# Attention stage of a two-layer block: shared exponentials and a split chunk sum in the back half, two recurrences in place of one double-width one in the front half

## Chip, cores and metric

One Trainium2 chip, one core. The metric is the device time of one execution in microseconds. The kernel before was run three times: 2640.01, 2651.15 and 2665.25 us, median 2651.15.

## The reference

Two layers on `x` of shape (8, 512, 128). Only the attention of the first layer is touched. For each of 8 sequences of 512 tokens, with 16 heads of 8 channels, it computes (heads and batch left out of the indices):

```
q, k, v = x Wq, x Wk, x Wv          q, k with an RMS norm per head
w = silu(short convolution of x wA wB), normalised per head
beta = 2 sigmoid(x beta_w);  G = cumsum(log_sigmoid(x g_w + g_b))
L = I + strictly_lower(w w^T) * beta;    A = L^-1 strictly_lower(w k^T)
S = q k^T - lower(q w^T) (beta A)
P = softmax over j <= i of (S * scale + G_i - G_j);    o = P v;    y = o Wo
```

The triangular solve is the costly part. After the attention come a routed mixture of 16 experts, a second layer with a state-space mixer, and a spiking network; they are not touched.

## The kernel before, in words

**Stages.** `layer0_attention` runs nine stages with a barrier between them (`started`, `over`, `go`). Each sequence has a front half and a back half. The first stage is the front of sequence 0 alone. Seven stages, a loop on each engine, run the back of sequence b beside the front of sequence b+1. The last stage runs the back of sequence 7 beside the routing of the experts. Front and back share the four compute engines; on each engine one string of letters (`ORDER`, for the last stage `ORDER_END`) says piece by piece whose turn it is, and `weave` lays the pieces down so. Every engine executes its queue in that order and waits on semaphores. `b` is a piece of the back, `f` of the front, `r` of the routing. In the first stage there is only the program's own order.

**Front.** Norm, projections, short convolution and gates fill banks 0 to 3 of PSUM. Tokens are cut into 32 chunks of 16. The solve within a chunk is a recurrence over the distance d = 1 to 15 on arrays of 32(16-d) columns. In each step VectorE makes products `tU` (L742) and `tX` (L747), TensorE sums them per head (L992 and L998), VectorE scales the sums to `yU` (L761) and `yX` (L765), and GpSimd subtracts them from `K0` (L397) and `X2` (L402). `X2` holds two arrays side by side, the queries and the weights: `tX`, `yX` and the subtraction take both in one instruction of 2 x 32(16-d) columns; TensorE runs two matmuls under one wait. Beside them each step has a product `tS` (L730) and its sum (L983) for the scores within the chunk. At the end come transposes (L1007, L1012) and the transition matrices: four rounds of matmuls (L1023, L1028), copied out by VectorE (L778), each round waiting for the copies of the one before.

**Back.** It works in banks 4 to 7. Chunk transitions are composed (L1070 to L1097). The maxima of the scores are found: TensorE makes 40 score tiles (L1117, L1127, L1121), VectorE reduces each (L811). The maxima are combined (L817), turned into three bf16 parts (L824 to L836), and subtracted from the scores within the chunk, `Sdt` (L840). ScalarE takes the exponential of `Sdt` in place (L569); TensorE transposes it (L1146); ScalarE copies the transposes to `Pd` (L573). VectorE multiplies the turned maxima by a row mask into `aux_m` (L845) and sums the row of `Sdt` (L850, `own`).

**Distances.** For each of 16 distances TensorE spreads a row of `Pd` over a bank (L1157), VectorE multiplies it with the values `vown` (L866), and GpSimd adds the product to `oi` (L422 for distance 0, L429 for the other 15). Two product buffers and three banks (`LANES` = 3) limit how far one runs ahead of the other.

**Scores.** 40 jobs of 128 x 512 scores, in 14 groups of three (the last of one). For each job TensorE writes a bf16 part (L1172), which waits for the exponential that last used that bank, then fp32 parts (L1181 or L1184); ScalarE takes one exponential per job from PSUM (L580); TensorE multiplies with the values into bank 7 (L1196). After each of the four query blocks VectorE copies bank 7 out (L856, `raws`). At the end TensorE turns the four blocks (L1215) and adds `oi` (L1220), and the tail is: totals (L879), reciprocal (L883), scaling (L888), transposes (L1226), copy (L583), output projection (L1231), gate (L894), residual (L901).

Of the kernel before, what the change touches and what calls it, by code (L numbers as in the profile page):

```python
# [14 lines left out]
G4 = 4  # L15
# [105 lines left out]
def load_small(nc, dram, w, label):  # L121

    loaded = nc.alloc_semaphore(label + "_small")
    with nc.Block() as block:

        @block.sync
        def _(sp):
# [6 lines left out]
    'pe': ('bbbbbbbbfbbfbbbbbbbbbbbffbbfbbbffbbbbbbbfbbbbbbbbbfbfbbbfbbbbbffbbbbbbfbbbbbfbbbbbfbbbbbbbbbbffbbbbf'  # L134
           'bbbbbfbffbfbffbbbbbbbbfbfbbfbffbbfbfbfbbbfbbbbffbbfbbbbbbfbfbbffbbbbbbbbbbbfbfbbbbbbfffbbfbbfbbbbbbb'
           'bbbffbfbbbbbbffbffbbbbbbffbbbbbbbfbbbbbbfbbbbbbbbbfbbbbbbbbfbbbbbbbbbfbb'),
    've': ('fbfbfbbbbbbbfffffbfffbffffbffffbbbbfffbbbbffffbbbbfffbbbbfbbbbffbbbbfbbbbffbbbbffbbbbfbbbbfbfbfbfbbf'
           'bbfbfbffffbfbbfbbfbbffbffbfbfbfbfbfbfbfbffffffffffffbfffffffbfffffffffffffffffffbffffffffffffbbbbbbb'
           'bbfffbb'),
    'act': ('bfbfbfbfbffbbbbfbfffbbbbffbfbffbffbfbbbbbbbbbbbbbbbfbfbbbbb'),  # L140
    'po': ('bbbbbbbfffffffffbffffbbbbbfbfbbbfbfbbbbfbfbffffffffffffff'),
# [4 lines left out]
    'pe': ('brbbbbbrbbbbrrbbbbrbbbbrbrbbbbbbbbbbrbrrbbrbbrbbrbbbbbbbbrbbrrbbbbbbrbbbbrbrbbbbbbbbbbbbbbbbbbbbbbbb'  # L146
           'bbbbbrrbrbbbbrbbbbbrbrbbbbbbbbbbbrbbbrrbbbbbbrbbbbbrbbbrbbbbbbbbbbbbbrbbbbbrrbbbbbbbbrbbbbbrbrbbbbbb'
           'bbbbbbbbbrbbbbbbrrbbbbbbbbrbbbbbrbrrbbbbbbbbbbbbbbbbbb'),
    've': ('rrbrrbrbbbbrrrrrrbrrrrrrrrrrrrrbbrrrrrbrrbrrrrbrrrrrrrrrrrrrrrrrrbrrrbrbbbbbbrrrrrrrrrrbbbbrrrrrrrrb'
           'bbbrrbbbbrrbbbbrbbbbrbbbbrbbbbrbbbbbbbbbbbrbbrrrrbrrrbrbrrbrrbrbrrbrbrbrrbrbrrrrbbrbbbrrrrrrrrrrrrrr'  # L150
           'rrrrbrrrrrrrrbrrrrrrrrrrrrrrrrrrrrrrrrrbrrrrrrrrrrrrrrrrrrrrrrrrrbbbbbbbbbbb'),
    'act': ('brrbbrrbrbrbbbrbbbbrrbrrbbrrbbbrbbbrrrrrrrbrrrrrbbrrrrrrbrrbbrbrrbrrbrrbrbbrrbrrbrrbrrbbb'),
    'po': ('bbbbbbbrrrrrrrrrrrrrrrrrrrrrrrrrrrrrrrrrrrrrrrrrrrrrrrrbbbbbbbbbbbbrrrbbbbbrrrrrrrrrrrrrrrrrrrrrrrrr'
           'rrrrrrrrrrrrrrrrrrrrrrrrrrrrrrrrrrrrr'),
# [39 lines left out]
def layer0_attention(nc, ps, xs, cst, wts, mods, dram, hrows, R):  # L194

    ctx = ExitStack()
    with ctx:
# [19 lines left out]
        NB, LANES = 128 // C, 3  # L217
# [21 lines left out]
        def in_steps(ap):  # L239
# [21 lines left out]
        Pd = Sdt[:, :, :].rearrange("p t e -> p (t e)").rearrange("p (a t) -> p a t", a=2)  # L261
# [3 lines left out]
        oi, pv = prep[:, 6 * T:7 * T], prep[:, 7 * T:9 * T].rearrange("p (a t) -> p a t", a=2)  # L265
# [26 lines left out]
        GROUPS = [range(n, min(n + LANES, NJ)) for n in range(0, NJ, LANES)]  # L292
# [11 lines left out]
        e_tU, e_tX, e_pU, e_pX = ev("tU", C - 1), ev("tX", C - 1), ev("pU", C - 1), ev("pX", C - 1)  # L304
        e_yU, e_yX, e_uU, e_uX = ev("yU", C - 1), ev("yX", C - 1), ev("uU", C - 1), ev("uX", C - 1)
# [15 lines left out]
        e_rep, e_mulv, e_oi = ev("rep", C), ev("mulv", C), ev("oi", C)  # L321
# [51 lines left out]
        def _(po):  # L373
# [6 lines left out]
            def front(over_back):  # L380
# [9 lines left out]
                for d in range(1, C):  # L390
# [8 lines left out]
                    x = X2[:, :, :].rearrange("p a (c s) -> p a c s", s=C)[:, :, :, right]  # L399
                    yield  # L400
                    po.wait_ge(*e_yX(d - 1))
                    nc.gpsimd.tensor_tensor(x, x, yX[:, :, 0:n].rearrange("p a (c s) -> p a c s", c=NC),  # L402
                                            ALU.subtract).then_inc(e_uX.sem, 1)
            def back():
# [18 lines left out]
                for d in range(1, C):  # L423
                    n = NC * (C - d)
                    yield
                    po.wait_ge(*e_mulv(d))
# [28 lines left out]
        def _(act):  # L455
# [70 lines left out]
            def back():  # L526
                for n in range(1, NB):
                    if n == 6:
                        yield
                        act.wait_ge(*e_auxp())  # L530
                        nc.scalar.activation(aux_l[:, :], ps[:, 7, :], ACT.Identity, bias=con("one_rows")).then_inc(e_auxl.sem, 1)
                        yield
                        act.wait_ge(*e_auxl())
                        for r in range(4):
                            nc.scalar.activation(aux_g[:, r, :], aux_l[:, :], ACT.Copy,
                                                 scale=con("row_of4")[:, r:r + 1]).then_inc(e_auxg.sem, 1)
# [67 lines left out]
        def _(ve):  # L604
# [17 lines left out]
            def front(tiles, over_back):  # L622
# [110 lines left out]
                for d in range(1, C):  # L733
# [11 lines left out]
                    if d >= 2:  # L745
                        ve.wait_ge(*e_uX(d - 2))
# [1819 lines left out]
```

## Time and profile before

| | us |
|---|---|
| median of 3 runs | 2651.15 |
| lowest, highest | 2640.01, 2665.25 |
| the profiled execution, its own time | 2658.67 |
| its span, first to last instruction | 2656.7 |
| mean granted TensorE clock of it | 0.813 |

The span is what the views below measure; 2.0 us of the execution lie around it. PE is TensorE's matmuls, PEld its weight loads, DVE VectorE, ACT ScalarE, POOL GpSimd. The granted clock is in shares of full speed: 1.0 is 2.4 GHz, 0.5 is 1.2 GHz.

### The profile page before, as it was taken

How to read it: one execution, taken by the hardware profiler on the slowest of the kernel's cores; microseconds unless marked ns; L12 is line 12 of the kernel's file. 1: busy time of each engine (PE TensorE's matmuls, PEld its weight loads, DVE VectorE, ACT ScalarE, POOL GpSimd, SP SyncE). 2: the span in 40 equal slices, each digit the busy share in tenths (PEclk: the TensorE clock that was granted, in tenths of full speed). 3: DMA queues.
4: the chain of work that ended last, by engine and by line, in shares of the span. 5: the costliest groups of instructions: out<-in, count | busy, mean ns of one | idle time of the engine just before them, and what ended most of it. 6: DMA issues, size and time to landing. Idle time of an engine off the chain costs nothing. (4 is left out here: it accounts for less than half of the span.)

```text
span 2656.7 us, 42480 instructions
## 1 busy us (share of the span) xinstructions
PE 2156.0 (81%) x15738; PEld 1382.6 (52%) x15738; DVE 1548.3 (58%) x3173; ACT 853.4 (32%) x1866; POOL 974.0 (37%) x940
## 2 busy tenths in 40 slices
PE   2568898798898798798898898889299992578885
PEld 2145455356356356356356356556199991243443
DVE  4547827826836836826836834653353332688996
ACT  0103033033033033033023022222056661567683
POOL 0232502501511511511421422555355555876221
PEclk8678878878878888879878878555599995788997
DMA  3101101100200200200200200101422221110000
GB/s 110 32 1 41 41 1 32 50 1 10 72 1 10 72 1 10 72 1 7 75 1 5 77 1 23 39 23 38 182 70 71 71 70 65 41 38 26 9 9 12
DMA packets 137043, 100.43 MB, mean 38 GB/s; under 512 B 14802, under 2 KB 127635, under 8 KB 136723
## 3 DMA queue, kind: packets, MB, share of 16 engines
q1 hardware_dynamic: 128658, 80.92, 10.1%
q0 software_dynamic: 8192, 16.79, 2.0%
q8 instruction: 140, 2.29, 0.4%
q14 instruction: 53, 0.43, 0.1%
HBM read 36.90 MB, written 56.62 MB: 35 GB/s over the span
## 5 line engine op out<-in xcount | busy, mean ns | idle before, releaser
L580 ACT ACTIVATE a_prep<-ps 128x512 f32<-128x512 f32 x320 | 168.6, 598 | 494.0 <-PE ps L1181 348.0
L397 POOL TENSOR_TENSOR a_K<-a_K,a_yU 128x480 f32<-128x480 f32 (+14 forms) x120 | 83.6, 697 | 371.1 <-DVE a_yU L761 371.1
L811 DVE TENSOR_REDUCE a_mpart<-ps 128x4 f32<-128x512 f32 x320 | 198.5, 682 | 35.3 <-PE ps L1121 28.3
L1718 ACT ACTIVATE b_hid<-ps,b_stage 128x128 f32<-128x128 f32 x576 | 164.7, 368 | 139.9 <-PE ps L1823 139.9
L998 PE MATMUL ps<-a_txy,cst 128*128 128x480 f32 (+14 forms) x480 | 178.8, 506 | 35.1 <-DVE a_txy L747 34.9
L402 POOL TENSOR_TENSOR a_X<-a_X,a_txy 128x960 f32<-128x960 f32 (+14 forms) x120 | 153.6, 1280 | 133.1 <-DVE a_txy L765 132.0
L1702 POOL COPY b_stage<-b_w 128x1028 f32 x144 | 150.2, 1044 | 128.5 <-PE ps L1832 128.5
L778 DVE TENSOR_TENSOR a_mats<-ps,cst 128x512 f32<-128x512 f32 x112 | 69.9, 684 | 153.9 <-PE ps L1028 153.5
L1967 POOL DMA_INDIRECT c_got<-rows_y,packed x128 | 142.7, 1115 | 39.0 <-issue 35.9
L1823 PE MATMUL ps<-b_hTp,b_stage 128*128 128x128 f32 x1152 | 153.9, 277 | 0.0
L1832 PE MATMUL ps<-b_stage,b_hid 128*128 128x128 f32 x1152 | 152.9, 276 | 0.3 <-ACT b_hid L1718 0.3
L998 PEld LDWEIGHTS ps<-a_txy,cst 128*128 128x128 f32 x480 | 98.7, 240 | 104.1 <-DVE a_txy L747 56.7
L1823 PEld LDWEIGHTS ps<-b_hTp,b_stage 128*128 128x128 f32 x1152 | 141.7, 194 | 0.0
L1832 PEld LDWEIGHTS ps<-b_stage,b_hid 128*128 128x128 f32 x1152 | 141.0, 193 | 0.5 <-ACT b_hid L1718 0.5
L992 PE MATMUL ps<-a_tU,cst 128*128 128x480 f32 (+14 forms) x240 | 105.7, 530 | 43.4 <-DVE a_tU L742 41.1
L1396 POOL DMA_INDIRECT rows_h<-a_tS,r_slot x112 | 109.5, 977 | 84.6 <-issue 49.8
L765 DVE TENSOR_TENSOR a_txy<-a_wf,ps 128x960 f32<-128x960 f32 (+14 forms) x120 | 82.3, 686 | 98.6 <-PE ps L998 98.5
L1196 PE MATMUL ps<-a_prep,a_values 128*32 128x128 f32 x2560 | 132.5, 351 | 1.0 <-DVE a_shared L856 0.9
L1117 PE MATMUL ps<-a_aux_g,a_g_hotb 24*128 24x512 bf16 (+1 forms) x320 | 96.5, 428 | 40.6 <-DVE a_mpart L811 35.7
L747 DVE TENSOR_TENSOR a_txy<-a_bw,a_X 128x960 f32<-128x960 f32 (+14 forms) x120 | 90.0, 750 | 56.2 <-POOL a_X L402 56.2
L405 POOL COPY a_vown<-a_vf 128x512 f32<-128x512 f32 x8 | 4.9, 610 | 319.4 <-SPq L359 277.7
L1196 PEld LDWEIGHTS ps<-a_prep,a_values 128*32 128x32 f32 x2560 | 81.5, 136 | 73.5 <-issue 55.5
(456 smaller groups left out, 4773.0 us busy)
## 6 DMA issues: line engine op xcount, KB each, us to landing
rows_h<-a_blank SPq DMA_DIRECT2D x66, 512.0 KB, 6.3
b_hrow<-rows_h SPq DMA_DIRECT2D x144, 64.0 KB, 1.7
rows_y<-b_orow SPq DMA_DIRECT2D x144, 64.0 KB, 1.5
b_w<-in_wexp SPq DMA_DIRECT2D x16, 514.0 KB, 10.6
gate<-p_gates SPq DMA_DIRECT2D x4, 512.0 KB, 4.0
c_got<-rows_y,packed POOLq DMA_INDIRECT x128, 2.5
out<-xs SPq DMA_DIRECT2D x8, 256.0 KB, 2.3
cst<-in_const SPq DMA_DIRECT2D x1, 1865.5 KB, 8.4
```

Source lines behind the costliest of these rows:

```text
L402: nc.gpsimd.tensor_tensor(x, x, yX[:, :, 0:n].rearrange("p a (c s) -> p a c s", c=NC), ALU.subtract).then_inc(e_uX.sem, 1)
L580: nc.scalar.activation(Pt[:, n % (2 * LANES), :], ps[:, 4 + n % LANES, :], ACT.Exp).then_inc(e_exp.sem, 1)
L811: nc.vector.tensor_reduce(mpart[:, i, j, 4 * g:4 * g + 4], ps[:, 4 + n % 4, :].rearrange("p (r j) -> p r j", r=4), AX.X, ALU.max).then_inc ...
L992: mm(ps[:, 0, 0:n], con("block8"), tU[:, 0:n], start=True, stop=True).then_inc(e_pU.sem, 1)
L998: last = mm(ps[:, 1 + a, 0:n], con("block8"), tX[:, a, 0:n], start=True, stop=True)
L1196: last = mm(ps[32 * r:32 * r + 32, 7, 128 * g:128 * g + 128], vflat[:, v0:v0 + 32], Pt[:, n % (2 * LANES), 128 * r:128 * r + 128], start=j ...
L1396: nc.gpsimd.indirect_dma_start(hrows, bass.IndirectOffsetOnAxis(R.slot[:, n, k:k + 1], 0), R.htok[:, b % 2, t, :], None).then_inc(R.e_sent ...
L1702: nc.gpsimd.tensor_copy(stage[:, p % 3, :], we[:, bass.ds(e, 1), :]).then_inc(e_stage.sem, 1)
L1718: last = nc.scalar.activation(hid[:, p % 2, f, :], ps[:, p % 2, 128 * f:128 * f + 128], ACT.Gelu, bias=stage[:, p % 3, AT_B1 + f:AT_B1 + f ...
L1823: last = mm(ps[:, q % 2, 128 * f:128 * f + 128], stage[:, q % 3, 128 * f:128 * f + 128], hTp[:, q % 2, :], start=True, stop=True, skip_gro ...
L1832: last = mm(ps[:, 4 + r % 2, 0:D], hid[:, r % 2, f, :], stage[:, r % 3, F + D * f:F + D * f + D], start=f == 0, stop=f == NF - 1, skip_gro ...
L1967: nc.gpsimd.indirect_dma_start(got[:, b % 2, k, t, :], None, yrows, bass.IndirectOffsetOnAxis(R.packed[:, n, k:k + 1], 0))\
```

## The change

It has two parts, and new order strings for all engines (not shown; where the prediction needs them it tells them in words).

Front: the double-width `tX`, its sum, `yX` and the subtraction become two of each, one on the queries and one on the weights, with waits of their own:

```diff
@@ VectorE, in each step d
-  nc.vector.tensor_tensor(by_chunk2(tX[:, :, 0:n]), both(bw, left),
-                          X2 as "p a c s" [:, :, :, right], ALU.mult).then_inc(e_tX.sem, 1)
+  for a in range(2):
+      yield
+      if d >= 2:
+          ve.wait_ge(*e_uX(2 * d - 4 + a))
+      nc.vector.tensor_tensor(by_chunk(tX[:, a, 0:n]), chunks(bw[:, :])[:, :, left],
+                              chunks(X2[:, a, :])[:, :, right], ALU.mult).then_inc(e_tX.sem, 1)
...
```

Back, in order of the program:

```diff
@@ buffers
+  NB, LANES, DEPTH, NEAR = 128 // C, 3, 3, C // 2
+  DISTANCES = [d for i in range(NEAR) for d in (i, NEAR + i)]      # 0, 8, 1, 9, ... 7, 15
-  Pd = Sdt, seen as [128, 2, T]
+  Pd = shared[:, 7 * T:9 * T].rearrange("p (a t) -> p a t", a=2)
+  pv with three buffers;  far = prep[:, 10 * T:10 * T + NC * (C - NEAR)]
-  GROUPS = [range(n, min(n + LANES, NJ)) for n in range(0, NJ, LANES)]
+  GROUPS = [range(n, n + LANES) for n in range(0, NJ - 4, LANES)] + [range(NJ - 4, NJ - 2), range(NJ - 2, NJ)]
@@ ScalarE
-  exp of Sdt in place; copy of its transposes to Pd (after own)
+  nc.scalar.activation(Pd, ps[:, 5:7, :], ACT.Exp)                 # TensorE transposes Sdt before the exp
+  for r in range(4):                                               # was on VectorE
+      nc.scalar.activation(aux_m[:, r, :], ps[:, 7, :], ACT.Copy, scale=con("row_of4")[:, r:r + 1])
+  nc.scalar.activation(Sdt[:, :, :], Sdt[:, :, :], ACT.Exp)        # for own alone
-      for n in group:
-          nc.scalar.activation(Pt[:, n % (2 * LANES), :], ps[:, 4 + n % LANES, :], ACT.Exp)
+      nc.scalar.activation(Pt[:, at:at + width, :], ps[:, 4:4 + width, :], ACT.Exp)
@@ VectorE
+  products in the order of DISTANCES; after each pair
+      nc.vector.tensor_tensor(far[:, :, i:], far[:, :, i:], slot(NEAR + i, 2), ALU.add)   # i = 1 to 7
+  own after the distances, then raw_outputs(0), then
+  nc.vector.tensor_tensor(chunks(oi)[:, :, NEAR:], chunks(oi)[:, :, NEAR:], far, ALU.add)
@@ GpSimd
-  for d in range(1, C):        # adds to oi
+  for d in range(1, NEAR):
@@ TensorE
   def scores(k, group):
-      if n >= LANES: pe.wait_ge(*e_exp(n - LANES))
+      if k and lane == 0: pe.wait_ge(*e_exp(GROUPS[k - 1][-1]))
+  def turned_sum(i): the four turns and the oi sum of block i; block 2 runs before the
+      values of the group before the last, blocks 0 and 1 after the last values, then block 3
```

Buffers of the routing in the last stage move with it (`gate`, `hsq` and `part` lie elsewhere), and the second ScalarE pass over the row masks of the maxima is cut in two pieces.

## Rows read from the trace of the kernel before

The windows view has, behind stretch and length, the busy time and count of PE, PEld, DVE, ACT and POOL, then the granted clock.

**Rows 1.** Windows: the first stage, a slow and a quick loop stage.
```profile
71.00:206.00 135.00, 84.51 (x282) 40.94 (x282) 68.06 (x124) 12.27 (x22) 33.96 (x33) 0.69 0.06 16
...
408.00:610.00 202.00, 182.19 (x1488) 107.46 (x1486) 122.59 (x215) 50.22 (x98) 56.55 (x57) 0.82 0.09 27
...
811.00:1013.00 202.00, 175.11 (x1494) 104.70 (x1495) 124.16 (x225) 50.23 (x98) 60.88 (x64) 0.86 0.10 28
```
**Rows 2.** Windows in one loop stage: to the maxima, to the scores, scores, tail.
```profile
406.30:489.70 83.40, 71.99 (x526) 41.99 (x526) 64.17 (x101) 24.64 (x52) 21.25 (x17) 0.85 0.23 65
489.70:526.20 36.50, 28.73 (x89) 16.63 (x89) 31.64 (x53) 2.07 (x2) 26.97 (x27) 0.84 0.00 0
526.20:600.40 74.20, 73.95 (x800) 42.52 (x801) 21.20 (x51) 22.93 (x43) 9.98 (x18) 0.75 0.01 1
600.40:611.60 11.20, 7.93 (x79) 6.76 (x77) 7.04 (x18) 0.59 (x1) 0.12 (x1) 0.97 0.01 3
```
**Rows 3.** VectorE's timeline from the combined maxima to the first product (start, us, operation).
```profile
489.66 0.70 DVE L817 TENSOR_REDUCE a_mrow<-a_mpart 128x64 f32<-128x320 f32 x1
...
497.86 2.71 DVE L845 TENSOR_SCALAR a_aux_g<-ps,cst 128x512 bf16<-128x512 f32 x4
...
501.29 1.85 DVE L850 TENSOR_REDUCE a_mres<-a_Sdt 128x64 f32<-128x1024 f32 x1
...
505.02 1.82 DVE L742 TENSOR_TENSOR a_tU<-a_wf,a_K 128x320 f32<-128x320 f32 x1 [0.18 <-POOL a_K L397]
506.77 0.68 DVE L866 TENSOR_TENSOR a_prep<-ps,a_vown 128x512 f32<-128x512 f32 x1
```
**Rows 4.** Groups of instructions in the same stage: line, count, busy us, mean ns, idle before.
```profile
L811 DVE TENSOR_REDUCE a_mpart<-ps 128x4 f32<-128x512 f32 x40 | 24.8, 682 | 3.2 <-PE ps L1121 2.4 <-PE ps L1127 0.7
L998 PE MATMUL ps<-a_txy,cst 128*128 128x480 f32 (+14 forms) x60 | 22.5, 510 | 3.0 <-DVE a_txy L747 3.0
L992 PE MATMUL ps<-a_tU,cst 128*128 128x480 f32 (+14 forms) x30 | 13.4, 539 | 4.9 <-DVE a_tU L742 4.6 <-issue 0.3
L983 PE MATMUL ps<-a_tS,cst 128*128 128x480 f32 (+14 forms) x30 | 12.6, 509 | 0.7 <-DVE a_tS L730 0.7
L742 DVE TENSOR_TENSOR a_tU<-a_wf,a_K 128x480 f32<-128x480 f32 (+14 forms) x15 | 9.7, 649 | 0.6 <-POOL a_K L397 0.6
L866 DVE TENSOR_TENSOR a_prep<-ps,a_vown 128x512 f32<-128x512 f32 (+15 forms) x16 | 6.9, 433 | 1.0 <-POOL a_prep L429 1.0
...
L573 ACT COPY a_Sdt<-ps 128x1024 f32<-128x1024 f32 x1 | 1.0, 1012 | 5.2 <-DVE a_mres L850 5.2
```
**Rows 5.** Timeline: one group's three exponentials, and TensorE's next load behind the first.
```profile
542.99 1.58 ACT L580 ACTIVATE a_prep<-ps 128x512 f32<-128x512 f32 x3 [2.98 <-PE ps L1184]
543.65 0.09 PEld L1172 LDWEIGHTS ps<-a_aux_g,a_aux_l 32*128 32x128 bf16 x1 [0.20 <-ACT a_prep L580]
```
**Rows 6.** Groups in the first stage, 71 to 206 us.
```profile
L402 POOL TENSOR_TENSOR a_X<-a_X,a_txy 128x960 f32<-128x960 f32 (+14 forms) x15 | 19.7, 1317 | 16.1 <-DVE a_txy L765 16.1
L747 DVE TENSOR_TENSOR a_txy<-a_bw,a_X 128x960 f32<-128x960 f32 (+14 forms) x15 | 10.4, 694 | 16.5 <-POOL a_X L402 16.5
L397 POOL TENSOR_TENSOR a_K<-a_K,a_yU 128x480 f32<-128x480 f32 (+14 forms) x15 | 10.4, 693 | 25.6 <-DVE a_yU L761 25.6
L742 DVE TENSOR_TENSOR a_tU<-a_wf,a_K 128x480 f32<-128x480 f32 (+14 forms) x15 | 6.3, 420 | 0.0
```
**Rows 7.** The stage's tail: the last copies of matrices.
```profile
599.57 1.89 DVE L778 TENSOR_TENSOR a_mats<-ps,cst 128x512 f32<-128x512 f32 x3 [2.99 <-PE ps L1028]
```
**Rows 8.** A window in the last stage, from the combined maxima to the scores.
```profile
1725.00:1761.00 36.00, 25.82 (x97) 18.18 (x97) 25.73 (x76) 5.74 (x10) 19.38 (x23) 0.64 0.02 5
```
**Rows 9.** Timeline: the last instructions of the last stage.
```profile
1862.83 0.96 POOL L1396 DMA_INDIRECT rows_h<-a_tS,r_slot  x1 [0.30 <-issue]
1863.25 0.69 DVE L901 TENSOR_TENSOR xs<-xs,a_prep 128x512 f32<-128x512 f32 x1
```
**Rows 10.** A window late in the scores of the same loop stage.
```profile
557.00:573.00 16.00, 16.00 (x143) 10.09 (x144) 1.61 (x8) 3.93 (x8) 1.39 (x4) 0.50 0.00 1
```

More of the change, by code:

```diff
@@ L526, in back, with parts @@
             def back():
-                for n in range(1, NB):
[L528 to L536, printed above, removed]
+                def parts(two):
+                    yield
+                    act.wait_ge(*e_auxl())
+                    for r in two:
+                        nc.scalar.activation(aux_g[:, r, :], aux_l[:, :], ACT.Copy,
+                                             scale=con("row_of4")[:, r:r + 1]).then_inc(e_auxg.sem, 1)
+                for n in range(1, NB):
                     yield
@@ L578, in back @@
                         act.wait_ge(*e_pv(GROUPS[k - 2][-1]))
[L579 to L580 removed]
+                    at, width = LANES * (k % 2), len(group)
+                    nc.scalar.activation(Pt[:, at:at + width, :], ps[:, 4:4 + width, :], ACT.Exp).then_inc(e_exp.sem, width)
                 yield
@@ L836, in back, with raw_outputs, weighted, slot @@
                 nc.vector.tensor_tensor(mt[:, :, :, 8:12], res, mt[:, :, :, 4:8], ALU.subtract).then_inc(e_msp.sem, 1)
-                yield
-                ve.wait_ge(*e_mback())
-                sdt = Sdt[:, :, :].rearrange("p t (e h) -> p t e h", h=H)
-                nc.vector.tensor_tensor(sdt, sdt, ps[:, 7, 0:64].rearrange("p (t h) -> p t h", h=H).unsqueeze(2)
-                                        .broadcast_to([128, NT, 16, H]), ALU.subtract).then_inc(e_pdx.sem, 1)
-                yield
-                ve.wait_ge(*e_mT())
-                for r in range(4):
-                    nc.vector.tensor_scalar(aux_m[:, r, :], ps[:, 4, :], con("row_of4")[:, r:r + 1], None,
-                                            ALU.mult).then_inc(e_auxm.sem, 1)
+                def raw_outputs(i):
+                    yield
+                    ve.wait_ge(*e_pv(ENDS[i]))
+                    nc.vector.tensor_copy(raws[i], ps[:, 7, :]).then_inc(e_raw.sem, 1)
+                def weighted(p, out):
+                    d = DISTANCES[p]
+                    yield
+                    ve.wait_ge(*e_rep(p))
+                    nc.vector.tensor_tensor(out, ps[:, 4 + p % LANES, 0:NC * (C - d)].rearrange("p (c s) -> p c s", c=NC),
+                                            chunks(vown[:, :])[:, :, 0:C - d], ALU.mult).then_inc(e_mulv.sem, 1)
+                def slot(d, i):
+                    return pv[:, i, 0:NC * (C - d)].rearrange("p (c s) -> p c s", c=NC)
+                def add_far(i):
+                    yield
+                    ve.wait_ge(*e_mulv(2 * i + 1))
+                    if i >= 2:
+                        ve.wait_ge(*e_far(i - 2))
+                    nc.vector.tensor_tensor(far[:, :, i:], far[:, :, i:], slot(NEAR + i, 2), ALU.add).then_inc(e_far.sem, 1)
+                for i in range(NEAR):
+                    if over_front and i == 0:
+                        ve.wait_ge(*e_gdec())
+                    if i >= 2:
+                        ve.wait_ge(*e_oi(i - 2))
+                    yield from weighted(2 * i, slot(i, i % 2))
+                    if i >= 2:
+                        yield from add_far(i - 1)
+                    if i >= 2:
+                        ve.wait_ge(*e_far(i - 2))
+                    yield from weighted(2 * i + 1, slot(NEAR + i, 2) if i else far)
+                yield from add_far(NEAR - 1)
                 yield
@@ L875, in back @@
                 ve.wait_ge(*e_own())
-                for i in range(NT):
+                for n, i in enumerate((2, 0, 1, 3)):
                     yield
-                    ve.wait_ge(*e_osum(i))
+                    ve.wait_ge(*e_osum(n))
                     nc.vector.tensor_tensor(total[:, i, :], own[:, i, :], turned[i][:, :, DH], ALU.add)\
@@ L1136, in back @@
                 yield
-                pe.wait_ge(*e_msp())
-                for t in range(NT):
-                    last = mm(ps[:, 4, 128 * t:128 * t + 128], mtok[:, t, :], swapb[:, :], start=True, stop=True,
-                              skip_group_check=True)
-                last.then_inc(e_mT.sem, 1)
-                yield
-                pe.wait_ge(*e_pdt())
+                pe.wait_ge(*e_pdx())
                 for half in range(2):
@@ L1186, in scores, with values @@
                     last.then_inc(e_x.sem, len(group))
-                def values(n):
+                def values(n, at):
                     i, g, j = JOBS[n]
```

218 lines of the change are left out of this document (110 added, 108 removed).

## The prediction

> **What bounds the kernel now.** I read the windows view first, by stage. A loop stage takes 202 us, and seven of them are over half of the span; TensorE is busy for 175 to 182 us of one [rows 1]. The first stage, a front alone, takes 135 us with TensorE busy for 84.5: there it is a chain of waits, not an engine, that sets the time [rows 1].
>
> Then the same view inside one loop stage [rows 2]. The reader is to see four regimes. To the combined maxima (83.4 us) TensorE idles for 11.4 us: the groups view has 24.8 us of VectorE reductions there [rows 4], with the front's products between them, all in one queue. From the maxima to the first score job (36.5 us) it idles for 7.8 us, while VectorE (31.6) and GpSimd (27.0) are nearly full. In the scores (74.2 us) TensorE is busy for 73.95 us: it alone sets the time. In the tail (11.2 us) it idles for 3.3 us. So the stage is some 180 us of TensorE work and some 22 us of holes. An edit to VectorE, ScalarE or GpSimd pays only as far as it fills a hole; work of TensorE that is pushed out of an earlier stretch into the scores is paid there in full. The change removes no matmul.
>
> **One loop stage, part by part.** I sum for the stage of 205 us that the rows show.
>
> To the combined maxima. In the new order strings the first reduction stands behind the whole first step of the recurrence, and VectorE does the rest of step 4 ahead of the combined maxima, not behind them: four instructions at L742's mean of 0.65 us [rows 4] are 2.6 us. The split adds VectorE's fixed cost: in the first stage 15 short products at L742 take 6.3 us and 15 double ones at L747 take 10.4 [rows 6], so two short for one double cost (2 x 6.3 - 10.4)/15 = 0.15 us; six to eight of them stand here, 1 us. The new strings place the front's projections a little earlier; I take 0.6 us back. Sum +3.0; bounds -2 (the front waits less and its holes fill) and +6 (none is covered).
>
> From the maxima to the first product, 17 us before (489.66 to 506.77) [rows 3]. The change takes `aux_m` (2.71 us) and `own` (1.85 us) out of VectorE's queue ahead of the first product [rows 3], and one pass over 1024 columns (the copy, 1.01 us [rows 4]) out of the chain, since the exponential of the transposes writes `Pd` itself. Late next is the recurrence step that still stands between: its queries' product waits for GpSimd. `aux_m` becomes four ScalarE passes; ScalarE was idle for 5.2 us before its copy [rows 4], and the first score job comes 12 us later, so they cost nothing; without that cover, 2.7 us. Sum -5.6; bounds -3 and -8.
>
> Distances, 19.4 us before (506.77 to 526.20) [rows 2, 3]. Of the 15 additions on GpSimd 8 go, and VectorE gets 7 short ones and one into `oi` later. In the new strings distances 9 and up run with no front piece between them. VectorE's queue then holds 16 products, 6.9 us [rows 4]; 7 additions of 224 down to 32 columns, which no row shows: between 0 and the 0.42 us mean of L742 in the first stage, whose mean width is 256 [rows 6]. I take 0.3 each as their mean width is 128, 2.1 us. With them stand nine front pieces, 4.3 us at 0.42 to 0.50. An addition reads two SBUF operands while GpSimd reads as well, and the trace shows what that does: L742 took 1.82 us for 320 columns beside a GpSimd subtraction [rows 3], where its 15 sizes average 0.42 us in the first stage [rows 6]. I add 1.0 us. 14.3 for 19.4: -5.1; bounds -8 and 0. So the first score job comes 3.0 - 5.6 - 5.1 = -7.7 us: it is earlier by that.
>
> But the front is behind by then. Before, step 8 was through; now step 7 is under way. A step costs TensorE (22.5 + 13.4 + 12.6)/15 = 3.2 us [rows 4]; 1.2 steps move into the stretch where TensorE sets the time: +3.8 (bounds 0, if the recurrence was late anyway, and +5.5).
>
> Wide exponentials. Three passes at once take 1.58 us [rows 5]; a pass over 1536 columns is in no row. A third of the three is 0.53 us for 512 columns, and 1024 took 1.01 [rows 4]; another 0.48 gives 1.49, and I see no reason for much above 1.58. ScalarE isn't the bound. What changes is the wait: before, TensorE's next load followed 0.66 us after the first exponential began (542.99 to 543.65) [rows 5]; now it waits for all, some 1.6 us. TensorE has the values of the group before and a front piece to lay into the gap, and at half clock they fill it. I take 0.14 us for each of 14 groups: +2.0. Bounds: 0, and 14 x 0.95 = 13.3 if nothing covers.
>
> Tail. Three of four turned sums leave the end, but the matrices come later now: their rounds wait for VectorE's copies (1.89 us for three [rows 7]), and the last output copy and the totals share that queue. +1.5; bounds -1.5 (the turned sums gain and the rounds hide) and +5.
>
> Sum of a loop stage: -7.7 + 3.8 + 2.0 + 1.5 = -0.4; seven give -2.8.
>
> **First stage.** It has no back to hide in. In each step GpSimd's double subtraction follows the scaling and VectorE waits for it 16.5 us in all [rows 6]. Split, the second half of it runs beside VectorE's next products: 19.7 - 10.4 = 9.3 us leave the chain. Of the 16.1 us in which GpSimd waited for the scaling [rows 6], a share is the second matmul, which now overlaps as well; I take 5. VectorE pays 2 x 2.2 us. Sum -10; bounds 0 (two-operand products and GpSimd's subtractions now block each other in every step) and -18.
>
> **Last stage.** The same 5.6 us leave the chain and GpSimd's far additions go, in a stretch where TensorE idles for 10.2 of 36 us [rows 8]. Against it: the last scatter ends at 1863.79, within 0.2 us of the residual's end [rows 9], so GpSimd's queue is as late as the tail, though it waits on routing pieces that ride in the same queues. I take -7; bounds 0 and -10.2.
>
> **Sum.** -2.8 - 10 - 7 = -20. The profiled execution took 2658.67 us and would take 2639; it stands 7.5 above the median, and from the median of 2651.15 it is 2631.
>
> **The Trainium skill against the trace, twice.** The page "SBUF — State Buffer", section "Who interferes with whom", says that a VectorE instruction with two SBUF inputs contends with a GpSimd one that reads SBUF. The trace agrees (1.82 us for 0.42). It speaks against far additions on VectorE and against the split; what it would do is rival C. The page "TensorE: Matmul & The Clock Gate", Part 1, says that activity releases the clock's throttle. Here the granted clock was 0.50 for 16 us in which TensorE was busy for all 16 [rows 10], so filling holes need not win the clock back. By the rule it would, and that is rival A's second half.
>
> **Rivals.**
> A. The holes close as meant. The added TensorE waits in scores and tail are covered by front pieces; 3.5 us of them vanish, and a fuller queue keeps the clock nearer to the quick stage's 0.86, which with 175.1 us of TensorE work instead of 182.2 [rows 1] is worth up to 7 us a stage, of which I give 2. A stage gains 0.4 + 3.5 + 2 = 6: 2651 - 42 - 10 - 7 = 2592. For it: 22 us of holes. Against: the half clock under a full queue.
> B. Slower: the wide exponential is TensorE's new stall. Place: the first load of each score group. Price: 0.65 us in place of 0.14, 7 us a stage and 7 in the last. 2631 + 49 + 7 = 2687. It decides from 0.3 us a group on, where 8 x 14 x 0.18 eats the 20 us. For it: TensorE is 99.7% busy there, any stall counts. Against: the group's values and a front piece lie between.
> C. The two engines lock each other out. A stage gets 15 more two-operand products and 8 additions on VectorE, beside GpSimd pieces that are now halves back to back. A loop stage already loses 9.7 - 6.3 = 3.4 us on L742 alone [rows 4, 6]; I price another 3 us a stage and half of the first stage's gain: 2631 + 21 + 5 = 2657, no change.
>
> **How the numbers follow.** Forecast 0.42 (2631, own range 2611 to 2651), A 0.27, B 0.17, C 0.14. About 1% is what a measurement of this kernel tells from no change: 2624.6 and 2677.7. The forecast's range lies one third below the first: faster 0.14 + 0.27 = 0.41; same 0.28 + 0.14 = 0.42; slower 0.17. The range reaches from 2576, past A's 2592, to 2685, just short of B's middle: the loop stage's bounds of 8 us either way, seven times, make it so wide.
>
> **What would show it.** Loop stages within 2 us of 202 and the first near 125; the first score job 5 to 10 us earlier after a stage's start, and the scores 5 to 8 us longer; VectorE's first product some 11 us after the combined maxima; wide exponentials near 1.5 us; far additions under 0.4 us alone and above that beside GpSimd. Idle of TensorE ahead of L1172 above 4 us a stage would be B; loop stages under 197 us, A; L742 and the far additions with over 6 us of excess, C. I am wrong in kind if the first stage doesn't shorten, or if the stretch to the combined maxima, which I have growing, shrinks by several us.

## The result, and the profile after

The kernel after takes 2526.5 us (median of 10 runs, 2513.5 to 2539.6), the one before 2657.6 in the same session: ratio 0.952, interval 0.948 to 0.955. Forecast were 2631 us and a range down to 2576, so the time lies below both. The profiled executions span 2522.9 and 2656.7 us.

The windows view by stage, columns as ahead of [rows 1], for the kernel after: the first stage, three loop stages, then all seven.
```profile
70.90:193.20 122.30, 76.91 (x283) 39.39 (x284) 82.77 (x155) 12.27 (x22) 36.79 (x49) 0.72 0.06 18
193.20:378.10 184.90, 161.76 (x1488) 96.48 (x1487) 130.59 (x253) 51.40 (x76) 56.45 (x68) 0.92 0.11 30
378.10:569.30 191.20, 169.19 (x1488) 100.39 (x1488) 130.33 (x253) 51.31 (x76) 56.58 (x68) 0.87 0.10 29
569.30:756.80 187.50, 164.56 (x1488) 97.23 (x1488) 130.68 (x254) 51.41 (x76) 56.58 (x68) 0.90 0.10 30
...
193.10:1511.10 1318.00, 1155.73 (x10416) 686.08 (x10417) 913.64 (x1771) 359.43 (x532) 395.86 (x469) 0.90 0.10 29
```
The same view of the kernel before, its seven loop stages together.
```profile
206.20:1621.70 1415.50, 1254.05 (x10417) 741.73 (x10418) 865.72 (x1533) 351.56 (x686) 408.19 (x421) 0.83 0.10 27
```
The two long rows are the result in short. The seven stages are 97.5 us shorter. TensorE executes the same number of matmuls in 98.3 us less, and idles for 162.3 us where it idled for 161.5. No hole has closed on balance; the matmuls have become faster, at a mean granted clock of 0.90 for 0.83. The rest of the 133.8 us: the first stage 13.1, the last 20.9 (256.9 to 236.0), what follows 2.3.

The windows view inside one loop stage of the kernel after, cut at the same four marks as [rows 2].
```profile
378.10:469.00 90.90, 79.03 (x534) 43.96 (x534) 68.78 (x112) 25.18 (x52) 23.74 (x21) 0.82 0.21 59
469.00:495.30 26.30, 21.89 (x69) 12.89 (x69) 22.90 (x49) 4.39 (x6) 18.57 (x19) 0.78 0.00 1
495.30:555.70 60.40, 58.96 (x794) 36.34 (x793) 29.17 (x73) 21.15 (x17) 14.19 (x28) 0.94 0.01 2
555.70:569.30 13.60, 9.31 (x97) 7.20 (x96) 9.47 (x22) 0.59 (x1) 0.08 (x1) 1.00 0.01 2
```
Against [rows 2]: +7.5, -10.2, -13.8, +2.4. The third row is the surprise. TensorE idles there for 1.4 us, more than before (0.25), and the stretch is 13.8 us shorter.

Means of these stretches over the first six loop stages, worked out from the windows of each stage at the same marks. Each line is one profiled execution of a kernel; the names are those of the experiments below.
```
us: to maxima | to 1st product | distances | scores (granted clock) | tail | stage
before           82.8 | 16.9 | 19.7 | 70.7 (0.79) | 11.5 | 201.7
after            89.1 | 10.7 | 14.9 | 60.8 (0.94) | 13.6 | 189.1
before_newplaces 92.2 | 17.2 | 21.2 | 64.8 (0.87) | 13.5 | 208.9
after_oldplaces  84.7 | 15.6 | 21.1 | 87.3 (0.72) | 10.4 | 219.1
narrow_exp       88.0 | 10.7 | 14.9 | 60.6 (0.95) | 13.6 | 187.8
double_x         90.4 |  9.3 | 13.4 | 64.6 (0.90) | 13.6 | 191.4
before_wide_f32  81.3 | 16.9 | 21.7 | 73.3 (0.95) | 11.5 | 204.8
before_wide_bf16 83.1 | 17.1 | 19.9 | 69.7 (0.86) | 11.5 | 201.2
before_wide_late 82.3 | 16.9 | 19.8 | 72.2 (0.89) | 11.5 | 202.8
before_wide_early 82.6 | 17.1 | 20.5 | 76.9 (0.77) | 11.5 | 208.5
aux_m_ve         87.5 | 13.3 | 14.3 | 59.6 (0.96) | 13.6 | 188.3
far_pool         87.7 | 10.7 | 15.7 | 59.2 (0.97) | 13.6 | 186.9
after_wide_bf16  89.2 | 10.7 | 15.1 | 62.8 (0.97) | 13.6 | 191.4
after_oldend     89.0 | 10.7 | 15.2 | 60.4 (0.94) | 13.6 | 188.9
after_wide_end   87.3 | 10.7 | 15.1 | 59.5 (0.96) | 13.6 | 186.1
```
The last two differ from `after` in the last stage alone, so their loops show what one and the same code does from one execution to the next: 3 us of spread in a stage, 1.4 in the scores. A smaller difference between two lines says nothing.

**Where the clock was lost before.** Windows of the kernel before through the scores of [rows 2]: the last interval at half clock is the middle one.
```profile
526.20:552.90 26.70, 26.53 (x336) 15.65 (x340) 11.30 (x27) 8.38 (x17) 7.64 (x12) 0.94 0.01 1
552.90:587.10 34.20, 34.20 (x269) 19.42 (x261) 4.10 (x15) 10.46 (x21) 2.34 (x6) 0.50 0.01 1
587.10:600.40 13.30, 13.21 (x207) 7.46 (x204) 5.80 (x10) 4.09 (x8) 0.00 (x0) 1.00 0.01 1
```
Groups of TensorE in the middle one, then in the last.
```profile
L1196 PE MATMUL ps<-a_prep,a_values 128*32 128x128 f32 x144 | 9.1, 413 | 0.0
...
L1184 PE MATMUL ps<-a_shared,a_Kx 32*128 32x512 f32 x10 | 6.1, 1088 | 0.0
```
```profile
L1196 PE MATMUL ps<-a_prep,a_values 128*32 128x128 f32 x84 | 3.4, 283 | 0.0
L1184 PE MATMUL ps<-a_shared,a_Kx 32*128 32x512 f32 x14 | 3.3, 587 | 0.0
```
A score matmul of 512 columns takes 1.09 us at the lower level (1.2 GHz) and 0.59 at the upper (2.4 GHz), one of the values 0.41 and 0.28. For 34 us TensorE did not idle at all and stood at the lower one. What ran there: score matmuls with 32 rows, value matmuls with 32 columns, and of the front the last steps of the recurrence, which are short, and eight transposes of 128 columns (L1007, L1012). The recurrence's full-width matmuls (128 rows by 128 columns of weights: L983, L992 and L998) take 8.95 of the first 26.7 us. In the 34.2 us after that they are 24 instructions with 32 to 128 moving columns, 7.25 us at half clock, and the last stands 21 us in. So full-width matmuls are not absent there: they are few and short. The clock is back when the matrices are built (L1023, 512 columns at full width). Three of the seven loop stages look like this, with scores of 73.9 us. In the other four the clock comes back for some 7 us in the middle, half clock lasts 24 us instead of 34, and the scores take 67.9 to 69.5 us.

L998 alone in the first two of these windows, and its counterpart L1020 after, in the first two thirds of the scores.
```profile
526.20:552.90 26.70, 3.36 (x16) 2.39 (x16) 0.94 0.01 1
552.90:587.10 34.20, 3.35 (x12) 2.78 (x12) 0.50 0.01 1
```
```profile
495.30:522.00 26.70, 4.05 (x11) 2.15 (x10) 0.94 0.01 2
522.00:544.00 22.00, 4.89 (x24) 3.75 (x24) 0.92 0.01 1
```
After, the front arrives a step later, its longer steps stand among the score groups, the last five are bunched, and the matrices and one turned sum follow at once: with L1005 and L1014 it takes 8.1 of 26.7 us and then 9.9 of 22.0. Half clock is left for 7 us of the 60. This was my second theory, **F**: the full-width matmuls of the front between the score groups hold the clock; narrow ones let it fall though TensorE is busy. **H** is its opposite: half clock answers too much work. The experiments began with three others: P (the places of the pieces, by the order strings), W (the wait of the wide exponential gives TensorE rests) and S (the split).

Of before_newend one of the slower executions was profiled (scores of 76.0 us in a loop that is that of before), so only its last stage is read.

### The profile page after: what moved, and what is told of

The parts are those of the page before. It is cut to its first block and busy times, and to the rows that moved or that the text cites. A ratio compares the mean times of both kernels' runs of the same rounds, so it can differ in the third digit from the quotient of the medians.

```text
span 2522.9 us, 42719 instructions
## 1 busy us (share of the span) xinstructions
PE 2028.3 (80%) x15738; PEld 1311.0 (52%) x15738; DVE 1610.8 (64%) x3445; ACT 861.9 (34%) x1690; POOL 955.9 (38%) x996
## 5 line engine op out<-in xcount | busy, mean ns | idle before, releaser
L591 ACT ACTIVATE a_prep<-ps 128x1536 f32<-128x1536 f32 (+1 forms) x112 | 155.7, 1391 | 382.0 <-PE ps L1201 237.0
L405 POOL TENSOR_TENSOR a_X<-a_X,a_txy 128x480 f32<-128x480 f32 (+14 forms) x240 | 177.7, 754 | 120.3 <-DVE a_txy L771 119.3
L1020 PE MATMUL ps<-a_txy,cst 128*128 128x480 f32 (+14 forms) x480 | 175.2, 477 | 8.9 <-DVE a_txy L753 8.6
L771 DVE TENSOR_TENSOR a_txy<-a_wf,ps 128x480 f32<-128x480 f32 (+14 forms) x240 | 97.6, 418 | 88.9 <-PE ps L1020 86.7
L753 DVE TENSOR_TENSOR a_txy<-a_bw,a_X 128x480 f32<-128x480 f32 (+14 forms) x240 | 142.5, 616 | 10.5 <-POOL a_X L405 10.5
L1138 PE MATMUL ps<-a_aux_g,a_g_hotb 24*128 24x512 bf16 (+1 forms) x320 | 109.5, 454 | 31.7 <-DVE a_mpart L817 30.3
L1020 PEld LDWEIGHTS ps<-a_txy,cst 128*128 128x128 f32 x480 | 85.4, 219 | 69.3 <-DVE a_txy L753 36.3
L1014 PE MATMUL ps<-a_tU,cst 128*128 128x480 f32 (+14 forms) x240 | 94.8, 480 | 29.9 <-DVE a_tU L747 29.0
L1816 DVE COPY b_hTp<-ps 128x128 f32<-128x128 f32 x144 | 41.9, 291 | 119.5 <-PE ps L1845 103.4
L1216 PE MATMUL ps<-a_prep,a_values 128*32 128x128 f32 x2560 | 111.2, 298 | 0.6 <-ACT a_prep L591 0.6
L2385 PE MATMUL ps<-c_num,s_wbd 128*128 128x512 f32 x128 | 70.6, 635 | 43.7 <-DVE c_num L2277 33.2
```

The lines of the kernel that those rows point to most:

```text
L405: nc.gpsimd.tensor_tensor(x, x, yX[:, a, 0:n].rearrange("p (c s) -> p c s", c=NC), ALU.subtract).then_inc(e_uX.sem, 1)
L591: nc.scalar.activation(Pt[:, at:at + width, :], ps[:, 4:4 + width, :], ACT.Exp).then_inc(e_exp.sem, width)
L753: nc.vector.tensor_tensor(by_chunk(tX[:, a, 0:n]), chunks(bw[:, :])[:, :, left], chunks(X2[:, a, :])[:, :, right], ALU.mult).then_inc(e_tX ...
L1020: mm(ps[:, 1 + a, 0:n], con("block8"), tX[:, a, 0:n], start=True, stop=True).then_inc(e_pX.sem, 1)
L1216: last = mm(ps[32 * r:32 * r + 32, 7, 128 * g:128 * g + 128], vflat[:, v0:v0 + 32], Pt[:, at, 128 * r:128 * r + 128], start=j == i and g = ...
```

## The experiments

**Places exchanged.** Both kernels with the loop's order strings of the other, each piece put where its counterpart stands.
```
-    'pe': ('bbbbbbbbfbbfbbbb...
+    'pe': 'bbbbbfbbbfbffbff...      (ve, act, po likewise; nothing else)
```


> The code of before, its loop's four order strings replaced by ones that put each piece where its counterpart stands in the kernel after. Theory P (the places of the front's pieces win the clock back in the scores; the parts of the change are not needed for it): the scores fall from 70.7 us to about 61, their granted clock rises from 0.79 to above 0.90, the time is 0.97 to 0.98 of before. Theory W (the one wait per group of a wide exponential does it): the clock in the scores stays at or below 0.83, ratio 0.995 to 1.01. Theory S (the split does it): as W.

> The code of after, its loop's order strings replaced by ones that put each piece where its counterpart stood before. Theory P: the scores go back to 70 us or more at a clock near 0.8, ratio 0.975 to 0.985 (what is left is the first and last stage and the shorter chain). Theories W and S: the scores stay near 61 us at a clock above 0.9, ratio 0.95 to 0.96.

Measured: 1.021 (1.015 to 1.027) and 1.038 (1.031 to 1.044). Windows of the scores in one stage each: before's code with the new places, then after's code with the old.
```profile
543.20:608.90 65.70, 64.08 (x782) 37.91 (x782) 20.93 (x53) 22.72 (x43) 11.65 (x17) 0.86 0.01 1
```
```profile
533.40:621.20 87.80, 80.41 (x808) 47.22 (x808) 27.14 (x69) 21.31 (x17) 10.20 (x23) 0.71 0.01 1
```
With before's code the new places alone shorten the scores by 5.9 us and lift their clock to 0.87; with after's code the old places take it down to 0.72, and add waits of 7 us. The first has neither W nor S and wins clock, the second has both and loses it: neither can be the cause alone. P's own figures are met in part (64.8 us at 0.87 for 61 above 0.90). And both times are worse than I expected: the new places cost before's code 9.4 us ahead of the maxima, 1.5 in the distances and 2.0 in the tail. So the places pay only with the shorter back that the change brings, and the back's parts only with their places. (The mapping is mine; a better one for either code may exist.)

**Narrow exponentials.** After, with one exponential for each bank.
```
-  nc.scalar.activation(Pt[:, at:at + width, :], ps[:, 4:4 + width, :], ACT.Exp)
+  for lane in range(len(group)):
+      nc.scalar.activation(Pt[:, at + lane, :], ps[:, 4 + lane, :], ACT.Exp)
-  if k and lane == 0: pe.wait_ge(*e_exp(GROUPS[k - 1][-1]))
+  if k: pe.wait_ge(*e_exp(GROUPS[k - 1][lane]))
...
```


> The kernel after, with one exponential per job (512 columns) and each first load of a bank waiting for that bank alone, as before. Theory W: TensorE has no rest between groups, the clock in the scores falls to about 0.8 and they take about 70 us, ratio 0.975 to 0.985. Theory P: the clock stays above 0.9; the scores lose at most the 1.4 us in which TensorE idles there, ratio 0.948 to 0.955. My own rival B (the wide exponential costs TensorE time) would show as 0.94 to 0.948.

Measured: 0.954 (0.949 to 0.960); scores 60.6 us at 0.95. W is refuted, and so is my rival B: 60.6 for 60.8, the wide exponential costs the scores nothing that shows beside the spread of 1.4. It gains nothing either. ScalarE's groups in one stage, wide (after) and narrow:
```profile
L591 ACT ACTIVATE a_prep<-ps 128x1536 f32<-128x1536 f32 (+1 forms) x14 | 19.5, 1391 | 48.3 <-PE ps L1201 30.6 <-PE ps L1204 17.7
```
```profile
L592 ACT ACTIVATE a_prep<-ps 128x512 f32<-128x512 f32 x40 | 21.1, 598 | 47.4 <-PE ps L1202 30.5 <-PE ps L1205 16.9
```
It saves ScalarE 1.6 us a stage, in 48 us of idling.

**Double X.** After, with queries and weights in one instruction again.
```
-  for a in range(2): ... tX[:, a, 0:n] ... then_inc(e_tX.sem, 1)
+  ... tX[:, :, 0:n] ... then_inc(e_tX.sem, 2)       (yX, uX and the matmuls likewise)
```


> The kernel after, with the queries' and weights' products, matmuls and subtractions again as one double instruction each, in the first one's place; the second one's place is empty. Theory S (the split wins the clock): the scores go back to about 70 us, ratio 0.98 or more. Theories P and W: the loop stages move by under 2 us each, the first stage goes back from 122 to about 132 to 135 us, ratio 0.954 to 0.962.

Measured: 0.968 (0.962 to 0.974), between what S and what P and W gave. Its first stage takes 140.0 us for 122.3, where I had 132 to 135. Groups of that stage, after, then double: the two products around GpSimd's subtraction.
```profile
L753 DVE TENSOR_TENSOR a_txy<-a_bw,a_X 128x480 f32<-128x480 f32 (+14 forms) x30 | 18.6, 655 | 0.5 <-POOL a_X L405 0.5
...
L771 DVE TENSOR_TENSOR a_txy<-a_wf,ps 128x480 f32<-128x480 f32 (+14 forms) x30 | 11.8, 415 | 3.1 <-PE ps L1020 3.0
```
```profile
L758 DVE TENSOR_TENSOR a_txy<-a_bw,a_X 128x960 f32<-128x960 f32 (+14 forms) x15 | 10.4, 693 | 17.1 <-POOL a_X L404 17.1
L777 DVE TENSOR_TENSOR a_txy<-a_wf,ps 128x960 f32<-128x960 f32 (+14 forms) x15 | 10.4, 690 | 18.7 <-PE ps L1027 18.7
```
The split takes 32.2 us of waits (17.1 + 18.7 against 0.5 + 3.1) out of VectorE's queue and adds 9.6 us of work to these two lines. In the loop a stage is longer by 2.3 us and the scores by 3.8 (64.6 at 0.90). One profile can't tell 2.3 from the spread, but the medians agree: 2560.1 us is 33.6 above after, the first stage has 17.7 of that, and the rest is again 2.3 for each of seven stages. S has a share, not the whole.

**More full-width work.** The kernel before, with one matmul that computes nothing: the load behind it overwrites its bank.
```
   if n == group[0]:
+      mm(ps[:, 4 + n % LANES, :], con("block8"), vown[:, :], start=True, stop=True)
   bf16: mm(..., identb[:, :], aux_l[:, :], ...)
```


> The kernel before, with one more matmul ahead of the first load of each score group, in the same bank, which that load then overwrites: 128 rows by 128 columns of weights, 512 f32 columns moving (14 a stage, 0.6 us each at the upper clock, 8.4 us of pure extra work a stage). Theory F (it is the front's full-width matmuls between the score groups that hold the clock up; narrow score and value matmuls alone let it fall though TensorE is busy): the granted clock of the scores rises from 0.79 to above 0.90, the scores stay within 4 us of their 70.7 us although work was added, the last stage's scores (91.2 us at 0.54) fall below 82; ratio 0.98 to 1.00. Theory H (half clock is the answer to too much work, so more work makes it worse): clock at or below 0.79, scores at 79 us or more, ratio 1.03 or more.

> The same with bf16 operands (128 x 128 identity, 512 columns of a bf16 tile; 14 a stage, 0.25 us each, 3.5 us a stage). Theory F, if full width alone does it: clock of the scores above 0.87, scores at 66 to 70 us, ratio 0.97 to 0.99. Theory F, if it takes the long f32 matmuls of the front: clock near 0.80, scores at 73 to 75, ratio 1.00 to 1.01. Theory H: clock below 0.79, ratio above 1.01.

Measured: 1.004 (1.001 to 1.007) and 0.988 (0.981 to 0.995). One added matmul in the timeline (an f32 one is two instructions), the scores of one stage, and the added line alone in them (27 of 28 instructions; the first stands just ahead), all of the f32 run.
```profile
548.18 1.12 PE L1172 MATMUL ps<-a_vown,cst 128*128 128x512 f32 x2
```
```profile
528.20:601.30 73.10, 73.10 (x825) 39.50 (x824) 19.37 (x49) 22.85 (x43) 8.11 (x14) 0.95 0.00 1
...
528.20:601.30 73.10, 15.51 (x27) 4.16 (x26) 0.95 0.00 1
```
This is the clearest run. 15.5 us of TensorE's time go to matmuls that nothing needs, and the scores grow by 2.6, at 0.95 for 0.79. H is refuted, and F holds for the scores. Two of its figures are missed: the ratio is 1.004 for at most 1.00, and the last stage's scores take 85.2 us at 0.78, where I had below 82 (91.2 at 0.54 before). I had priced the matmul at 0.6 us; it takes 1.12. The bf16 one costs 0.44 us and lifts the clock to 0.86 (expected: above 0.87), and the kernel before becomes 1.2% faster though it computes more. Not all of that is the matmul's: the two profiled executions differ by 20.1 us, of which the seven loop stages have 7.0 and the last stage 5.4; the other 8 lie where the code is the same. What was not run is the control with a narrow matmul of the same length in the same place, so it is shown that these full-width matmuls bring the clock back, and not which of their properties does.

**Late or early.** The same f32 matmul in seven groups of the dry part, and in the first five.
```
+  if n == group[0] and 15 <= n < 36:        (early: n < 15)
```


> The kernel before with the extra full-width f32 matmul only ahead of the seven groups from the sixth to the twelfth, the part of the scores in which the front's matmuls have thinned out (from 27 us into the scores the granted clock stands at its lower level for 34 us). Theory F: the clock rises from 0.79 to above 0.92 and the scores get shorter although work was added: 7 x 0.6 = 4.2 us more, 9 to 11 us less, so 63 to 66 us for 70.7; ratio 0.975 to 0.985. Theory F without the place (any extra full-width work does it, wherever it stands): the same as the early one. Theory H: as before or slower, ratio 1.01 or more.

> The control: the same extra matmul only ahead of the first five groups, where the front's wide matmuls still come every few us and the clock is up for most of the time. Theory F with the place: nothing is won in the later groups, the clock of the scores stays below 0.85 and they take 71 to 74 us (5 x 0.6 = 3 us more, at most 2 us won from the short falls there); ratio 1.000 to 1.012. Without the place: 64 to 67 us, ratio 0.98.

Measured: 1.000 (0.996 to 1.004) and 1.017 (1.009 to 1.025). A window in the middle of the dry part of one stage, late, then early.
```profile
552.00:569.00 17.00, 17.00 (x179) 8.77 (x177) 3.46 (x12) 5.31 (x10) 1.73 (x5) 1.00 0.00 1
```
```profile
561.00:598.00 37.00, 37.00 (x289) 20.75 (x284) 4.00 (x15) 10.71 (x21) 2.33 (x6) 0.50 0.00 1
```
TensorE is busy for all of either window. Where the wide matmul stands among the narrow ones the clock is at its upper level, without it at the lower for 37 us. Seven wide matmuls there make the scores 4.7 us shorter than five elsewhere. F with the place holds for the clock. The expected times fail in both. Late: I had 63 to 66 us and a ratio below 0.985, and it is 72.2 for 70.7 before, at 0.89. The seven cost 8.8 us in the stage shown, not 4.2, and 14 us at half clock remain in it, 10 of them right behind the window shown and around the sixth of the added matmuls. One stage of the six took 80.1 us at 0.78 and the others 69.4 to 71.0: there the clock was down for the first 25 us, ahead of the added matmuls, with TensorE never idle and full-width matmuls of up to 512 columns among the rest, while the same code keeps it up in the other stages. F has no account of that, and why it fell is open. Early: 76.9 us at 0.77 for 71 to 74, and 1.017 for at most 1.012; five of them win nothing and cost their own time.

**With the kernel after.**


> The kernel after with the same bf16 matmul per group. Its loop scores stand at 0.94 already, so theory F gives the loop stages +1 to +3.5 us each, and the last stage (75.4 us at 0.69, no front in it) 0 to -8: ratio 0.950 to 0.960. Theory H: 0.96 or more.

> The kernel after with the f32 full-width matmul ahead of each score group in the last stage alone, where no front stands between the groups. Theory F: the clock of those scores rises from 0.69 to above 0.85, and although 8.4 us of work are added the stretch (75.4 us) doesn't grow by more than 2 us: ratio 0.948 to 0.953. Theory H: clock at or below 0.69, stretch above 84 us, ratio 0.955 or more.

Measured: 0.951 (0.944 to 0.958) and 0.954 (0.947 to 0.961). The bf16 one costs the loop's scores 2.0 us (62.8 at 0.97): little is left there to win. In the last stage its scores take 82.7 us at 0.67, where I had no more than 75.4. The f32 one has the clock of the last stage's scores at 0.79, less than expected, and the stretch takes 85.1 us with 19.5 us of added work, against 75.4 at 0.69 in the profile of after: expectation missed. How much the added work costs on balance stays open, as the same stretch takes up to 84.6 us in other profiles (see the last stage below).

**Two parts of the back.** aux_m made by VectorE again ahead of its first product; the far additions made by GpSimd behind the near ones.
```
+  if p == 0:
+      ve.wait_ge(*e_mT())
+      for r in range(4): nc.vector.tensor_scalar(aux_m[:, r, :], ps[:, 7, :], ...)
```
```
+  nc.gpsimd.tensor_tensor(far[:, :, d:], far[:, :, d:], f, ALU.add).then_inc(e_far.sem, 1)
```


> The kernel after, with the four parts of aux_m again made by VectorE ahead of its first product (four passes of 0.68 us, as before), not by ScalarE. If the shorter chain is what the change's 6.2 us from the maxima to the first product come from, 2.7 us of them come back: that stretch at 13 to 14 us, a loop stage 2 to 3 us longer, ratio 0.958 to 0.962. If TensorE's clock decides more than the chain, the loop stages move by less than 1 us: 0.950 to 0.956.

> The kernel after, with the seven additions of the far distances made by GpSimd, behind the near ones, in place of VectorE. If the distances were bound by GpSimd's additions: that stretch goes from 14.9 back to 17 to 19 us, ratio 0.958 to 0.965. My rival C (VectorE's two-operand additions and GpSimd's lock each other out, so the move to VectorE gains nothing): 14 to 15.5 us, ratio 0.950 to 0.955.

Measured: 0.949 (0.941 to 0.957) and 0.947 (0.938 to 0.956), neither to be told from after. To the first product 10.7 becomes 13.3 us (2.6, expected 2.7). The distances go from 14.9 to 15.7, not to 17 to 19: they were not bound by GpSimd's additions, and moving those to VectorE gains 0.8 us. The stage doesn't follow: 188.3 and 186.9 for 189.1. That is within the spread of the same code, so such terms can't be told by the whole.

**The last stage.** Only the end's order strings exchanged, mapped as above. The last stage lost 20.9 us between its own first and last instruction, 15.8 of them in the scores.


> The kernel after, the order strings of its last stage alone replaced by ones that put each piece where its counterpart stood before; the loop is untouched. If the places make the clock: the last stage's scores go from 75 to 85 us back to about 91 at a clock near 0.54, ratio 0.957 to 0.962. If the back's own changes do: 75 to 85 us at 0.60 to 0.69, ratio 0.948 to 0.955.

> The kernel before, the order strings of its last stage alone replaced by ones that put each piece where its counterpart stands after. If the places make the clock: those scores go from 91 to 85 us or less, the clock from 0.54 to 0.60 or more, ratio 0.990 to 0.998. If the back's own changes do: 90 us or more at 0.54, ratio 0.998 to 1.004.

Measured: 0.957 (0.950 to 0.963) and 1.007 (1.000 to 1.013). The scores of the last stage: before, after, after with the old end, before with the new.
```profile
1760.70:1851.90 91.20, 90.30 (x773) 58.67 (x773) 28.07 (x132) 28.39 (x58) 50.46 (x54) 0.54 0.12 38
```
```profile
1645.30:1720.70 75.40, 72.03 (x756) 46.17 (x755) 28.87 (x133) 26.10 (x30) 45.95 (x48) 0.69 0.13 43
```
```profile
1647.30:1735.00 87.70, 84.30 (x783) 56.20 (x783) 30.54 (x135) 27.88 (x33) 48.21 (x51) 0.62 0.12 38
```
```profile
1800.90:1878.90 78.00, 76.53 (x746) 46.91 (x745) 28.48 (x132) 27.73 (x56) 43.47 (x46) 0.64 0.12 38
```
The places take 13 us off before's scores and put 12 on after's; with 14 us more ahead of them, before gains nothing in all. But four runs with the end's order strings of after (narrow_exp, double_x, aux_m_ve, far_pool) have 82.0 to 84.6 us at 0.58 to 0.60 there, so against these the old end costs only 3 to 6. Of these double_x has after's code in this stage as well, with 82.0 us; after_oldplaces too has that code and those strings there, and has 76.2 at 0.69. With before's end the scores of before_newplaces take 93.8 at 0.52. Leaving the runs with added matmuls aside, every profile with the old end strings is above every one with the new, which makes it likely that the places matter; how the 15.8 us divide between them, the back's parts and the execution's own luck stays open.

## Why the prediction was right or wrong, point by point

**What bounds the kernel.** Right that TensorE sets the time in the scores. Wrong in what I took from it: "an edit to VectorE, ScalarE or GpSimd pays only as far as it fills a hole; work of TensorE that is pushed out of an earlier stretch into the scores is paid there in full". A full TensorE has two speeds, and the pushed work helped to choose between them. The trace of before held this already. The two windows of 202 us [rows 1] are not cut at the stages' ends; the stages behind them take 205.3 and 198.0 us, and 6.0 of these 7.3 us lie in the scores, 73.9 us at 0.75 and 67.9 at 0.82, for the same matmuls.

**To the combined maxima**, +3.0 (bounds -2 and +6): measured +6.3, right in sign, low in size; it lies just above the upper bound, where "none is covered". The run with before's code and the new places has +9.4 without a split, and double_x, with the new places and no split, has 90.4 for 89.1: the places, not the fixed cost of the split products, carry it.

**From the maxima to the first product**, -5.6: measured -6.2, and 2.6 of it given back by moving aux_m alone. Right, mechanism and size. The whole way to the first score job is 4.7 us shorter, for the 7.7 of the sum.

**Distances**, -5.1: measured -4.8. The sum holds and its reason doesn't. I had the far additions off GpSimd as what matters; with GpSimd doing them again 4.0 of the 4.8 us stay. New code in the old places has 21.1 us and old code in the new places 21.2, for 19.7 before: it takes both, and which part of the code (two accumulators, a third product buffer, what was moved ahead and behind) was not taken apart. A far addition takes 0.37 us on VectorE in a loop stage, 0.3 forecast.

**The front pushed into the scores**, +3.8, and **wide exponentials**, +2.0: the stretch has -9.9. This is the step that failed. It is off by 15.7 us a stage, seven times that is 110 us, and the whole time lies 104.5 below the forecast. The exponential's term is 0 as far as the spread of 1.4 us tells (its pass takes 1.451 us in the median, 1.49 forecast). The front's has the wrong sign: I priced the pushed matmuls as so much more work, and what they do to the clock of all the others I put at nothing. In place of it the runs showed the scores' clock at 0.94 for 0.79; the new places alone bring before's code 5.9 us there, and full-width matmuls that compute nothing bring its clock to 0.95. I did see that the scores stood at 0.75 and the quick stage at 0.86, and dropped it on one row: 16 us at 0.50 with TensorE busy for 16.00 [rows 10]. From it I concluded that filling holes "need not win the clock back". That is true, and the wrong question: the row shows that TensorE's busy time doesn't decide, and I didn't look at which matmuls ran there. The Trainium skill, page "TensorE: Matmul & The Clock Gate", Part 1, says that activity releases the throttle, and describes it by how busy the engine is. The trace agrees with the first half and not with busy time as its measure: 34.20 of 34.20 us busy at 0.50, and with seven wide matmuls among the same narrow ones, 17.00 of 17.00 us at 1.00.

**Tail**, +1.5: +2.1. **First stage**, -10: -13.1, the mechanism as put (VectorE's waits for GpSimd and for the second matmul); against the double form in the new kernel it is even 17.7. Within it my rival C is real and pays less than the split gains: the product that now stands beside GpSimd's subtractions takes 12.2 us for 15 where it took 6.3 [rows 6]. The page "SBUF — State Buffer" of the Trainium skill, section "Who interferes with whom", says that a VectorE instruction with two SBUF inputs contends with a GpSimd one that reads SBUF; this row agrees.
```profile
L747 DVE TENSOR_TENSOR a_tU<-a_wf,a_K 128x480 f32<-128x480 f32 (+14 forms) x15 | 12.2, 812 | 1.3 <-POOL a_K L399 0.5
```
In a loop stage the same line has 9.1 us, 9.7 before [rows 4]; rival C doesn't show there. **Last stage**, -7: -20.9, of which the maxima and the chain to the scores have 4.8, where I had 7, and its scores 15.8, at 0.69 for 0.54: a term that I hadn't listed. In the other profiles with the same end strings the scores take 76.2 to 84.6 us, not 75.4, so part of it may be luck.

**The rivals.** A, at 0.27, is the nearest, and right by its smaller half: I gave the holes 3.5 us a stage and the clock 2. The holes gave 0 on balance and the clock about 14, by other means than A's: not a fuller queue, as TensorE idles more in the scores (1.4 us for 0.25). B failed (narrow_exp), and C shows in the first stage alone.

## What to carry to other kernels

Where TensorE is full, read the granted clock of the stretch before pricing work that moves into it, and if it stands low, list which matmuls run there: here narrow ones with a few short full-width ones let it fall, and longer full-width work spread among them brought it back, which makes each of them 1.5 to 1.9 times faster. The work that does it has its own price: at 1.12 us a matmul nothing was won in all, at 0.44 the kernel took 1.2% less at best. A mean over a stage hides this; windows cut where the clock changes show it. And an order written out by hand belongs to its code: with the strings of the other kernel, both were slower than the kernel before.

## What the runs showed of the hardware

- TensorE, never idle, stood at its lower level for 34 us with narrow matmuls (32 rows, or 32 columns) and 32 full-width ones of 32 to 128 moving columns; one 128 x 128 x 512 f32 matmul of 1.12 us per group brought the scores from 0.79 to 0.95, a bf16 one of 0.44 us to 0.86.
- The same code had its clock down for the first 25 us of the scores in one stage of before_wide_late and up in the others.
- Between the levels a value matmul goes from 0.41 to 0.28 us, a score matmul of 512 columns from 1.09 to 0.59.
- An exponential over 1536 columns of three banks takes 1.451 us, three over 512 take 3 x 0.598 = 1.79 of busy time.
- 15 two-operand products of VectorE beside GpSimd's subtractions: 12.2 us, and 6.3 in the kernel before.
